# Scan loop of a macaron block: the gate product of each half taken by the Vector engine from PSUM

### Which function is being tuned?

```python
x_and_res = x @ in_proj_w.T + in_proj_b
x_b, res = jnp.split(x_and_res, [D_INNER], axis=-1)
...
x_b = jax.nn.silu(conv(x_b))
delta, b, c = jnp.split(x_b @ x_proj_w.T, [DT_RANK, DT_RANK + D_STATE], axis=-1)
delta = jax.nn.softplus(delta @ dt_proj_w.T + dt_proj_b)
# per step in time: h = exp(delta*a) * h + delta*b*u ; y = sum over the states of h * c
y = _selective_scan(x_b, delta, a, b, c)
y = y + x_b * D_param
y = y * jax.nn.silu(res)
return y @ out_proj_w.T + out_proj_b
```

### Which lines change?

The Vector engine multiplies each unit's sum by the gate from PSUM, behind the scan of step 2 of the next unit; ScalarE's copy and GpSimd's product are gone, and TensorE opens the next sum when the product (`yg`) is done instead of the copy (`y`).

```diff
+            def gate_sum(i):
+                b, h = UNITS[i]
+                dve.wait_ge(m2["sum"], NS * (i + 1))
+                if i == 0:
+                    dve.wait_ge(m1["g"], NC * HV)
+                nc.vector.tensor_tensor(g[:, h, b * L:(b + 1) * L], bk01[:, :], g[:, h, b * L:(b + 1) * L], ALU.mult
+                                        ).then_inc(m2["yg"], 1)
...
                 nc.vector.tensor_tensor_scan(hst[k % 3][:, :], dA[k % 2][:, :], dBu[k % 3][:, :], 0.0,
                                              ALU.mult, ALU.add).then_inc(m2["scan"], 1)
+                if i > 0 and n == 2:
+                    gate_sum(i - 1)
...
             n_ter1.first(dve, 0)
-            dve.wait_ge(m2["sum"], STEPS)
-            last_b, last_h = UNITS[-1]
-            nc.vector.tensor_tensor(g[:, last_h, last_b * L:(last_b + 1) * L], bk01[:, :],
-                                    g[:, last_h, last_b * L:(last_b + 1) * L], ALU.mult).then_inc(m2["yg"], 1)
+            gate_sum(len(UNITS) - 1)
...
-            def gate(i):
-                b, h = UNITS[i]
-                pool.wait_ge(m2["y"], i + 1)
-                nc.gpsimd.tensor_tensor(g[:, h, b * L:(b + 1) * L], ysb[:, :], g[:, h, b * L:(b + 1) * L], ALU.mult
-                                        ).then_inc(m2["yg"], 1)
...
-                if i > 0 and n == 5:
-                    gate(i - 1)
...
             def open_sum(i):
                 b, h = UNITS[i]
                 if i > 0:
-                    pe.wait_ge(m2["y"], i)
+                    pe.wait_ge(m2["yg"], i)
...
-            def take_sum(i):
-                act.wait_ge(m2["sum"], NS * (i + 1))
-                if i > 0:
-                    act.wait_ge(m2["yg"], i)
...
-                nc.scalar.copy(ysb[:, :], bk01[:, :]).then_inc(m2["y"], 1)
...
-                if i > 0 and n == 4:
-                    take_sum(i - 1)
```

More of the change, by code:

```diff
@@ L219, in macaron_kernel @@
             "xp", "xdbc", "hi", "rest", "mid", "s3", "dt", "abs", "e", "w", "ln",
-            "t", "s", "delta", "zc", "du0", "du", "B", "dBu", "dBup", "dA", "scan", "hC", "sum", "y", "yg", "op", "xupd", "bias", "hClast")}
+            "t", "s", "delta", "zc", "du0", "du", "B", "dBu", "dBup", "dA", "scan", "hC", "sum", "yg", "op", "xupd", "bias", "hClast")}
         c_out = [sem(f"c_out{b}") for b in range(B)]
```

### What did one profiled run look like?

How to read it: one execution, slowest core, us unless ns; L and a number is a source line. 1 busy time by engine, 2 the same in 40 slices (tenths; PEclk the granted TensorE clock), 3 DMA queues, 4 the chain that set the end, 5 groups by cost and what they waited for, 6 DMA issues and landing times.

```text
span 643.4 us, 10234 instructions
## 1 busy us (share of the span) xinstructions
PE 532.4 (83%) x3922; PEld 308.3 (48%) x3922; DVE 467.9 (73%) x902; ACT 261.4 (41%) x395; POOL 332.5 (52%) x249
## 2 busy tenths in 40 slices
PE   4997899999998999998587847787677777788996
PEld 2774677777776774754122312332232223235653
DVE  4678777686695466659864869789959996998532
ACT  1334655564563343235474332443235232331321
POOL 3255203002001025654136698969987996994643
PEclk9998998988996999999665988797979877899999
DMA  6000000000000000000068033335361336000011
GB/s 188 2 1 2 3 2 3 2 3 3 2 3 2 0 2 1 2 0 0 20 280 365 5 131 130 132 130 196 130 254 74 130 147 243 1 2 1 2 34 33
DMA packets 12322, 42.74 MB, mean 66 GB/s; under 512 B 2857, under 2 KB 8754, under 8 KB 10226
## 3 DMA queue, kind: packets, MB, share of 16 engines
q1 hardware_dynamic: 11458, 41.56, 16.9%
q10 hardware_dynamic: 816, 0.53, 0.3%
HBM read 40.78 MB, written 1.31 MB: 65 GB/s over the span
## 4 chain that ended last, share of the span: by engine, by line
PE 43%; issue 18%; POOL 16%; DVE 14%; ACT 6%; DMA 1%; POOLq 0%; ACTq 0%; DVEq 0%
POOL hC L1035 7%; PE bk L443 7%; PE bk L454 6%; DVE hst L952 5%; PE bk L667 5%; PE bk L653 4%; POOL dBu L1022 3%; PE bk L642 3%; PE bk L1108 3%; PE bk L1098 2%; POOL rows L411 2%; DVE rows L826 2%; PE bk L630 2%; PE bk L466 2%; PE bk L1066 2%
## 5 line engine op out<-in xcount | busy, mean ns | idle before, releaser
L1035 POOL TENSOR_TENSOR hC<-hst,rows 128x1024 f32<-128x1024 f32 x63 | 153.3, 2455 | 45.8 <-DVE hst L952 45.6
L1108 PE MATMUL bk<-hC,ident 128*128 128x512 f32 x256 | 139.7, 685 | 17.3 <-POOL hC L1035 17.2
L952 DVE TENSOR_TENSOR_SCAN hst<-bk,dBu 128x1024 f32<-128x1024 f32 x64 | 144.6, 2277 | 7.9 <-issue 6.1
L1208 ACT ACTIVATE bk<-delta,aneg 128x1024 f32<-128x1024 f32 x64 | 71.4, 1117 | 137.9 <-DVE hst L952 135.7
L1108 PEld LDWEIGHTS bk<-hC,ident 128*128 128x128 f32 x256 | 53.8, 219 | 84.3 <-issue 50.7
L286 POOL TENSOR_TENSOR veps<-mv,lneps 128x4 f32<-128x4 f32 x24 | 5.0, 208 | 169.8 <-DVE mv L258 169.8
L932 DVE TENSOR_TENSOR dBu<-bk,du 128x1024 f32<-128x1024 f32 x48 | 57.9, 1206 | 31.5 <-PE bk L1087 31.4
L540 DVE TENSOR_REDUCE smax<-bk 128x4 f32<-128x512 f32 x64 | 43.7, 683 | 26.6 <-PE bk L642 26.6
L503 ACT ACTIVATE rows<-bk 128x512 f32<-128x512 f32 x64 | 38.2, 597 | 57.2 <-PE bk L443 57.2
L1087 PE MATMUL bk<-s,sel 96*128 96x512 bf16 x96 | 31.4, 411 | 33.8 <-DVE dBu L932 33.8
L766 ACT COPY g<-bk 128x512 f32<-128x512 f32 x64 | 37.3, 583 | 51.7 <-PE bk L653 51.1
(11 more groups left out here) (175 smaller groups left out, 829.6 us busy)
## 6 DMA issues: line engine op xcount, KB each, us to landing
rows<-c_rows SPq DMA_DIRECT2D x16, 2048.0 KB, 7.1
rows<-c_rows SPq DMA_DIRECT2D x4, 1024.0 KB, 9.4
x<-in_x_dram SPq DMA_DIRECT2D x4, 256.0 KB, 5.2
out_dram<-x SPq DMA_DIRECT2D x4, 256.0 KB, 2.3
wmoe<-in_w_dram ACTq DMA_DIRECT2D x2, 256.0 KB, 5.4
wup<-in_upT_dram SPq DMA_DIRECT2D x1, 256.0 KB
wdn<-in_downT_dram SPq DMA_DIRECT2D x1, 256.0 KB
wproj<-in_in_wT_dram SPq DMA_DIRECT2D x1, 256.0 KB
```

Of the source, the lines that this page charges most:

```text
L952: nc.vector.tensor_tensor_scan(hst[k % 3][:, :], dA[k % 2][:, :], dBu[k % 3][:, :], 0.0, ALU.mult, ALU.add).then_inc(m2["scan"], 1)
L1035: nc.gpsimd.tensor_tensor(hC[k % 4][:, :], hst[k % 3][:, :], crep[:, k % 12, :], ALU.mult).then_inc(m2["hC"], 1)
L1108: last = nc.tensor.matmul(bk01[:, r * CH:(r + 1) * CH], ident[:, :], hC[k % 4][:, r * CH:(r + 1) * CH], start=False, stop=(k % NS == NS - ...
L1208: nc.scalar.activation(dA[k % 2][:, :], delta[:, i, :], ACT.Exp, scale=aneg[:, h * NS + n:h * NS + n + 1]).then_inc(m2["dA"], 1)
```

### What were the times without the change?

| what | us |
|---|---|
| median of 3 runs | 643.41 |
| lowest and highest run | 640.92, 643.46 |
| the profiled execution's own time | 645.17 |
| span of the profile | 643.4 |
| TensorE matmul busy | 532.4 (83%) |
| Vector engine busy | 467.9 (73%) |
| ScalarE busy | 261.4 (41%) |
| GpSimd busy | 332.5 (52%) |

### What was expected?

It took the hole at each change of halves, hung on the sum's bank, and behind it the Vector engine as bounds; three changes of 1.0 to 1.5 us give 3 to 4.5 us, hence 639.6 us, 8 in 10 between 635.5 and 642.5.

### Did it help?

Run time went down by 0.86%.

The kernel after the change takes 636.91 us, median of 7 runs, against 641.68 us of 7 runs of the kernel before beside it; ratio 0.9914, 95% interval 0.9886 to 0.9943, which is 5.5 us of 641.68 (3.7 to 7.3); the two medians lie 4.8 us apart. The span of its profile is 635.2 us.

The account below looks back on a forecast made before the run.

Parts of the forecast that it names:

- The release: At each change of halves, the new product starts when the second scan ends, freeing TensorE about 1.0 us earlier.
- The added product: Product from PSUM added to the Vector engine, 1.23 us by the last half's, falling into its hole at the change of halves.
- the Vector engine's hole: Vector engine's wait at the change of halves for TensorE's spread of B, to shrink from 5.7 to about 3.5 us.
- The rival: Added 3 x 1.23 us paid in full on a bounding Vector engine, TensorE's slow opening giving nothing back: 645.5 us; slower 0.07.
- GpSimd's 2.36 us: Work taken from GpSimd in each of three halves, mostly not won because the Vector engine becomes the only bound behind the hole.
- The 0.5 us per unit: In the scan loop, a scan's 0.5 us wait for GpSimd's product, counted as won from GpSimd's lighter load.
- the forecast sum: Gain over three changes of halves, 1.0 to 1.5 us each, 3 to 4.5 us in all.
- The clock: TensorE's clock, mean 0.61 while opening the sum, may fall less after a shorter wait; possible extra gain, no size given.
- The likeliest case: Predicted time of the whole kernel after the change, 639.6 us.

### Why was the prediction right, and which terms were off?

**The cause.** The gain of 0.86% by the ratio (5.5 us; the medians are 636.91 and 641.68 us) comes in the main from the three changes of units, where TensorE may open the next sum earlier. Counted from the end of the scan that both ways of emptying the bank follow, TensorE started its opening 2.21 us later with ScalarE's copy and 1.17 us later with the Vector engine's gate. The place of the emptying alone moves the time either way. With nothing changed in the kernel before but the place of ScalarE's copy, one decay earlier, it took 631.89 us, 1.45% below before. With the Vector engine's gate of the changed kernel put one scan later, it took 647.63 us, 0.87% above before.

**The release, forecast 1.0 us earlier per change of units: right.** It measured 1.04 us, and TensorE's wait fell from 3.98 us to between 2.81 and 2.94 us. The reasoning was that the copy stood behind a decay that waits for a scan, then took 1.00 us, while the product could start as the scan ended.

**The added product, forecast to fall into the Vector engine's hole: right.** The hole was to shrink from 5.7 to about 3.5 us; it measured 3.85, 2.60 and 2.35 us, the last two smaller because TensorE's opening was also shorter there. The product took 1.20 us, as the 1.23 us of the last unit's had said. The rival, that 3 x 1.23 us would be paid in full, needed a hole that did not absorb them; its 645.5 us is not their sum on the base of 643.41 us either, which is 647.1. The kernel with the gate one scan later (647.63 us) had the product ahead of a hole too, 7.19, 6.04 and 5.72 us long, and lost by the late release and not by the product.

**GpSimd's 2.36 us, forecast as mostly not won: right.** With a product of that size put back on GpSimd, the changed kernel kept its gain (637.09 us, ratio 0.9922, interval 0.9893 to 0.995); with GpSimd's gate left out of the kernel before, it took 641.06 us, ratio 0.9988 (0.9964 to 1.0012). GpSimd was busy 53.94 of 61.0 us and still had slack, because it too stood 5.9 us at the change of units for a scan.

**The 0.5 us per unit that was counted for a scan's wait on GpSimd's product: wrong.** The wait is as long after (0.5 us), and it stayed 0.5 us in the first three units of every kernel that was run, with GpSimd's load at 51.4 and at 53.9 us. It is no backlog that a lighter load could clear. In the kernel before, GpSimd had stood idle 1.21 us for a scan just ahead of it, and then ran three products in a row, of which the waiting scan needs the third:

```profile
454.19 2.35 POOL L1035 TENSOR_TENSOR hC<-hst,rows 128x1024 f32<-128x1024 f32 x1 [1.21 <-DVE hst L952]
456.50 2.35 POOL L1004 TENSOR_TENSOR du<-delta,u 128x1024 f32<-128x1024 f32 x1
458.81 2.36 POOL L1022 TENSOR_TENSOR dBu<-rows,du 128x1024 f32<-128x1024 f32 x1
...
461.19 2.29 DVE L952 TENSOR_TENSOR_SCAN hst<-bk,dBu 128x1024 f32<-128x1024 f32 x1 [0.47 <-POOL dBu L1022]
```

The upper end of the forecast sum, 1.5 us per change, rested on this term.

**What took its place.** A relief of the Vector engine did come from GpSimd, but another: a sum of two SBUF tiles in the softplus (L920) ran 2.34 us when GpSimd was at work and 1.19 us when it came first, while a neighbour (L907) rose from 2.02 to 2.60 us. Together that is -0.57 us in each of two units. It appears in all three profiles without GpSimd's gate and in none of the three with that load (in the changed kernel the Vector engine is busy 54.7 us per unit, and 55.3 us with the load put back). The Trainium skill, page "GPSIMD Engine Reference", section "Specifications", says that GpSimd shares its SBUF interfaces with the Vector engine and that instructions of the latter with two SBUF inputs contend. The trace agrees: L920 has two SBUF inputs, and the gate with one input in PSUM took 1.20 us beside a running GpSimd.

**The clock, forecast as a possible extra if it falls less after a shorter wait: the extra was there, the reason is not borne out.** From the start of TensorE's opening to the start of the Vector engine's product that waits for it (L932, the held-up product) took 6.63 to 6.83 us before and 7.13, 5.87 and 5.61 us after, in all 1.7 us less. But the changed kernel with its gate one scan later, which has the longest wait, 6.1 to 6.25 us, shows almost the same row, 7.13, 5.98 and 5.67 us. The granted clock of the opening goes from 0.58 to 1.00 among kernels and changes of units, and the length of the wait does not order it. It also differs between two executions where their code is the same: the first unit's opening, ahead of everything that was changed, is 6.87 us from its product in the kernel before and 5.80 us in the kernel with GpSimd's gate left out.

```profile
349.10 3.78 PE L1098 MATMUL bk<-u,diagD 128*128 128x512 f32 x4 [1.10 <-ACT delta L1158]
...
355.97 1.23 DVE L932 TENSOR_TENSOR dBu<-bk,du 128x1024 f32<-128x1024 f32 x1 [11.04 <-PE bk L1087]
```

```profile
346.05 3.62 PE L1096 MATMUL bk<-u,diagD 128*128 128x512 f32 x4 [1.10 <-ACT delta L1157]
...
351.85 1.23 DVE L932 TENSOR_TENSOR dBu<-bk,du 128x1024 f32<-128x1024 f32 x1 [11.20 <-PE bk L1085]
```

Within an opening the matmuls start 0.85 us apart at the half rate and 0.43 us apart at the full one; what varies is how many of them run at the half rate. The Trainium skill, page "TensorE: Matmul & The Clock Gate", Part 1, says that the clock gate grants only a half and a full rate, and that how many matmuls run at the half rate at the start of a kernel varies between its runs. The trace agrees with the two rates, and shows such a variation in the middle of a kernel. Whether the 1.7 us are a property of the changed kernel or of its one profiled execution stays open.

**The sum.** In the two profiles, the time from the first unit's held-up product to the gate of the last unit fell from 230.09 to 224.33 us, by 5.76 us. TensorE's three waits give 3.25 us of it, its shorter openings 1.7 us and the softplus 1.1 us, about 6 us together. Counted on the Vector engine, its three holes shrank by 8.2 us, the three products took 3.6 us and the softplus gave back 1.1 us, 5.7 us. So of the forecast 3 to 4.5 us, the release of 1.0 us per change is what was measured, the 0.5 us per change was not there, and the openings and the softplus, which the sum left out, came on top.

The range of 635.5 to 642.5 us held the time. The likeliest case of 639.6 us was 2.7 us too high, and 1.7 us of that is the base: it was counted from 643.41 us, the median of 3 runs, where 7 runs gave 641.68 us. The gain itself was forecast as 3.8 us and measured as 4.8 us by the medians and 5.5 us by the ratio, whose interval of 3.7 to 7.3 us just holds the forecast.

### What carries over to other kernels?

When two engines are equally busy and both have one hole at the same place, look at what fills that hole, not at the load: here a PSUM bank that had to be emptied, and opening it 1 us earlier was worth more than 2.4 us of work taken off an engine. Before moving the emptying to another engine, try to move it forward in the queue that it is in: one decay earlier gave 9.3 us by the ratio, where the new engine gave 5.5. For an engine that works its queue in order, count all that stands ahead of the place: here one step later meant a product and a scan, 3.3 us.

### What did the runs show of the hardware that I had not expected?

- Two SBUF inputs on the Vector engine against GpSimd are a matter of who comes first. Timelines around L907 and L920 in the kernel before, then in the kernel after:

```profile
501.07 2.01 DVE L907 SCALAR_TENSOR_TENSOR wmoe<-wmoe,xnT 128x1024 f32<-128x1024 f32 x1
...
505.26 8.95 POOL L1035 TENSOR_TENSOR hC<-hst,rows 128x1024 f32<-128x1024 f32 x3
...
509.66 2.35 DVE L920 TENSOR_TENSOR delta<-wmoe,wproj 128x1024 f32<-128x1024 f32 x1
```

```profile
495.48 2.36 POOL L1023 TENSOR_TENSOR dBu<-rows,du 128x1024 f32<-128x1024 f32 x1
...
496.31 2.60 DVE L907 SCALAR_TENSOR_TENSOR wmoe<-wmoe,xnT 128x1024 f32<-128x1024 f32 x1
...
505.48 1.19 DVE L920 TENSOR_TENSOR delta<-wmoe,wproj 128x1024 f32<-128x1024 f32 x1
505.64 3.25 POOL L1036 TENSOR_TENSOR hC<-hst,rows 128x1024 f32<-128x1024 f32 x1 [1.20 <-DVE hst L960]
```

  In the first, GpSimd was running and the sum took 2.35 us; in the second the sum started 0.16 us ahead and took 1.19 us, while GpSimd's product took 3.25 us against its usual 2.35.

  Whichever starts second is longer by about what the first has left. When the Vector engine's instruction started second, GpSimd's product had 0.93, 1.26 and 1.52 us left (L907 before, L920 before, L907 after), and the instruction took 0.81, 1.15 and 1.40 us more than the 1.20 us that L907 and L920 take when GpSimd does not hold them up. The product that GpSimd starts while such an instruction runs pays in turn: 3.33 us behind L920 before.
- The granted clock in the opening of a sum was 0.58, 0.71 and 0.74 in the kernel after, behind waits of 2.94, 2.81 and 2.94 us, and 1.00 in the same kernel with GpSimd's load put back, behind 2.11 us; behind the waits of 6.1 to 6.25 us, with the gate one scan later, it was 0.58, 0.69 and 0.73. With ScalarE's copy one decay earlier it was 0.71 three times, behind waits of 1.8 us.
